# Whole pairs of one expert first, odd units behind, in the slot layout of two mixture-of-experts layers

## The edit

In the one-expert layers an expert's count of units is split into whole pairs and at most one odd unit. The slots now begin with the whole pairs of all experts, in expert order, and the odd units follow. As there are 32 units of tokens and 8 experts, at least 12 of the 20 pairs hold one expert; these 12 are compiled as `pure`: their W1 products are 256 columns wide, and their W2 products of one expert are grouped. The other eight keep one expert for each unit. The slot arithmetic is longer, and the table of experts by unit is found from 16 ends in place of 8. The diff also has parameters for laying a layer out in two halves (`halves`, `amid`), which every layer leaves at 1 and empty, and tables for them in the constants that are loaded (256 more columns). The two-expert layers keep their layout (`A == W`).

```diff
+        UNITS = T // P + E
+        PURE = T // P // 2 - E // 2
+        PAIRS = dict(moe0=UNITS // 2, moe2=UNITS // 2, moe3=-(-(2 * T // W + E - 1)), moe6=-(-(2 * T // W + E - 1)))
...
+            s["align"] = P if stage in PACKED else W
+            s["pure"] = [stage not in PACKED or t % (UNITS // 2) < PURE for t in range(n // 2)]
...
# TensorE, W1 products
-                    for j, (at, width) in zip(js, ((0, P), (P, P))) if K == 1 else ((0, (0, W)),):
+                    for j, (at, width) in ((0, (0, W)),) if s["pure"][t] else zip(js, ((0, P), (P, P))):
                         o = bank[1 + 2 * r + u // 2][:, W * (u % 2) + at:W * (u % 2) + at + width]
                         wh, wl = (w[:, ds(e[j] + P * u, P)] for w in (w1hf, w1lf))
                         xh_t, xl_t = xT[:, at:at + width], xT[:, W + at:W + at + width]
# TensorE, W2 products
-                    for group in [(j,) for j in js] if K == 1 else (js,):
+                    for group in (js,) if s["pure"][t] else [(j,) for j in js]:
...
# VectorE, slot arithmetic of a one-expert layer (`done` waits for the operation, `also` does not)
-            done(nc.vector.tensor_scalar(raw, bank[7][:, TOTAL:TOTAL + E], (A - 1) / 2, 1.0 / A, ALU.add, ALU.mult))
-            done(nc.vector.tensor_scalar(before, bank[7][:, WITHIN:WITHIN + E], -1.0, None, ALU.add))
-            done(nc.vector.tensor_scalar(whole, raw, ROUND, ROUND, ALU.add, ALU.subtract))
-            done(nc.vector.tensor_tensor_scan(upto, ones_f[:, 0:E], whole, 0.0, ALU.mult, ALU.add))
-            done(nc.vector.scalar_tensor_tensor(raw, whole, -float(A), before, ALU.mult, ALU.add))
-            done(nc.vector.scalar_tensor_tensor(base, upto, float(A), raw, ALU.mult, ALU.add))
-            done(nc.vector.tensor_tensor(rt[:, R_C, :]..., inc..., base..., ALU.add))
+                also(nc.vector.tensor_scalar(whole, total(H), (P - 1) / 2, 1.0 / P, ALU.add, ALU.mult))
+                also(nc.vector.tensor_scalar(wide, total(H), -0.5, 1.0 / W, ALU.add, ALU.mult))
+                done(nc.vector.tensor_scalar(before, within(H), -1.0, None, ALU.add))
+                also(nc.vector.tensor_scalar(whole, whole, ROUND, ROUND, ALU.add, ALU.subtract))
+                done(nc.vector.tensor_scalar(wide, wide, ROUND, ROUND, ALU.add, ALU.subtract))
+                also(nc.vector.scalar_tensor_tensor(first, wide, -float(W), before, ALU.mult, ALU.add))
+                also(nc.vector.tensor_tensor_scan(upto, reset[2][:, E:E + H * E], wide, 0.0, ALU.mult, ALU.add))
+                done(nc.vector.scalar_tensor_tensor(odd, wide, -2.0, whole, ALU.mult, ALU.add))
+                also(nc.vector.tensor_tensor(groups(rt[:, R_C, :]), groups(inc), over_tiles(first), ALU.add))
+                for h in range(H):
+                    also(nc.vector.tensor_scalar(by_half(ends)[:, h], by_half(upto)[:, h], float(W), float(P * UNITS * h),
+                                                 ALU.mult, ALU.add))
+                done(nc.vector.tensor_tensor_scan(upodd, reset[2][:, E:E + H * E], odd, 0.0, ALU.mult, ALU.add))
+                done(nc.vector.scalar_tensor_tensor(by_half(odd_ends), by_half(upodd), float(P), ..., ALU.mult, ALU.add))
+                done(nc.vector.tensor_tensor(shift, odd_ends, ends, ALU.subtract))
+                done(nc.vector.scalar_tensor_tensor(before..., by_half(odd), -float(P), by_half(shift), ALU.mult, ALU.add))
+                also(nc.vector.scalar_tensor_tensor(part(rt[:, R_A, :]), part(rt[:, R_C, :]), 0.0, before..., ALU.is_ge, ALU.mult))
+                done(nc.vector.tensor_tensor(groups(rt[:, R_C, :]), groups(rt[:, R_C, :]), over_tiles(ends), ALU.add))
+                done(nc.vector.tensor_tensor(rt[:, R_C, :], rt[:, R_C, :], rt[:, R_A, :], ALU.add))
...
-            done(nc.vector.tensor_scalar(end, upto, float(A), None, ALU.mult))
+            if A == W:
+                done(nc.vector.tensor_scalar(end, upto, float(A), None, ALU.mult))
...
# VectorE, expert of each unit: 40 x 8 comparisons before, 40 x 16 after
+                    also(nc.vector.tensor_tensor(compared..., first_slot[:, o]..., per_e[0:1, 8:10, E * h:E * (h + 1)]..., ALU.is_ge))
+                dve.wait_ge(chain, n)
+                done(nc.vector.tensor_reduce(sums[0], compared, AX, ALU.add))
+                done(nc.vector.tensor_scalar(sums[1], sums[0], float(E), -float(E), ALU.is_ge, ALU.mult))
+                done(nc.vector.tensor_tensor(sums[1], sums[0], sums[1], ALU.add))
+                done(nc.vector.tensor_scalar(sums[1], sums[1], float(E - 1), None, ALU.min))
```

More of the change, by code:

```diff
@@ L40 @@
 C_RESET = 520
[L41 removed]
+C_RESET2 = C_RESET + 256
+C_END = C_RESET2 + 256
 def program(nc, d, out):
@@ L156, in program @@
         lg_row = rt[:, 11, :]
-        small = sb("small", [P, 6, NT])
+        small = sb("small", [P, 7, NT])
         pT = rt[:, 10, :]
@@ L164, in program @@
         W = 2 * P
-        ALIGN = {1: P, 2: W}
-        PAIRS = {k: -(-(k * T // ALIGN[k] + E - 1) * ALIGN[k] // W) for k in ALIGN}
-        SLOT_TILES = {k: 2 * n for k, n in PAIRS.items()}
+        UNITS = T // P + E
+        PURE = T // P // 2 - E // 2
+        PAIRS = dict(moe0=UNITS // 2, moe2=UNITS // 2, moe3=-(-(2 * T // W + E - 1)), moe6=-(-(2 * T // W + E - 1)))
+        PACKED = ("moe0", "moe2")
         BODY = 8
-        AHEAD = 4
         YRING = 4
@@ L172, in program, with place @@
         PART = NT // 2
-        NSLOT = SLOT_TILES[2]
-        iotas_i = sb("iotas", [P, P * PART + NT], mybir.dt.uint16)
+        NSLOT = 2 * UNITS
+        iotas_i = sb("iotas", [P, P * PART + 2 * NT], mybir.dt.uint16)
         iotas = iotas_i[:].bitcast(F16)
         iota = iotas[:, 0:P * PART].rearrange("p (c t) -> p c t", t=PART)
-        token_no = iotas[:, P * PART:P * PART + NT]
+        token_no = {h: iotas[:, P * PART + NT * (h - 1):P * PART + NT * h] for h in (1, 2)}
+        STEPS = NT // B
+        HSTEPS = STEPS // 2
+        def place(s, t):
+            return t if s["halves"] == 1 else t % STEPS // HSTEPS * PART + t // STEPS * HSTEPS + t % HSTEPS
+        by_halves = lambda ap: ap.rearrange("p (n h j) -> p h n j", n=B, h=2)
         slot_i = sb("slot_i", [P, 2, NT], I32)
@@ L182, in program @@
         token = sb("token", [P, NSLOT], I32)
[L183 to L189, removed]
+        per_e = sb("per_e", [P, 10, 2 * E])
+        assert UNITS % BODY == 0 and UNITS >= PAIRS["moe3"]
+        starts = sb("starts", [1, 3, 2 * UNITS])
+        flat0 = rt[0:1, 0:5, :].rearrange("p a b -> p (a b)")
+        pair_e = sb("pair_e", [1, 2 * UNITS // BODY], I32)
         block = ctx.enter_context(nc.Block())
@@ L567, in program, with tiles_of, gathered_by, stored_by @@
         brought = [sem(f"brought{k}") for k in range(TOK)]
-        GATHERED, YSTORED, BROUGHT = [[0] for k in range(BODY)], [[0] for r in range(YRING)], [0]
+        GATHERED, YSTORED, BROUGHT = ([[0] for i in range(n)] for n in (BODY, YRING, TOK))
         xdram, ydram = {}, {}
-        def tiles_of(k, t):
-            return 2 if ALIGN[k] == W else min(2, T // P + E - 1 - 2 * t)
-        for name, k in (("moe0", 1), ("moe2", 1), ("moe3", 2), ("moe6", 2)):
+        def tiles_of(stage, t):
+            return 1 if stage in PACKED and t % (UNITS // 2) == UNITS // 2 - 1 else 2
+        def gathered_by(s, t):
+            return gathered[t % BODY], GATHERED[t % BODY][s["index"]] + \
+                sum(16 * tiles_of(s["stage"], u) for u in range(t % BODY, t + 1, BODY))
+        def stored_by(s, r, pairs):
+            return ystored[r], YSTORED[r][s["index"]] + 16 * len(range(r, pairs, YRING))
+        for name, k, ring in (("moe0", 1, TOK), ("moe2", 1, TOK), ("moe3", 2, TOK), ("moe6", 2, TOK)):
             xdram[name] = nc.dram_tensor(f"xrows_{name}", [T, k * P], F32 if k == 1 else BF16, kind="Internal").ap()
-            ydram[name] = nc.dram_tensor(f"y_{name}", [SLOT_TILES[k] * P, P], F32, kind="Internal").ap()
+            ydram[name] = nc.dram_tensor(f"y_{name}", [PAIRS[name] * W, P], F32, kind="Internal").ap()
             for i in range(BODY):
-                mine = [t for t in range(PAIRS[k]) if t % BODY == i]
-                GATHERED[i].append(GATHERED[i][-1] + sum(16 * tiles_of(k, t) for t in mine))
+                GATHERED[i].append(GATHERED[i][-1] + sum(16 * tiles_of(name, t) for t in range(i, PAIRS[name], BODY)))
             for i in range(YRING):
-                YSTORED[i].append(YSTORED[i][-1] + 16 * len(range(i, PAIRS[k], YRING)))
-            BROUGHT.append(BROUGHT[-1] + 16 * (k * NT // TOK))
+                YSTORED[i].append(YSTORED[i][-1] + 16 * len(range(i, PAIRS[name], YRING)))
+            for i in range(TOK):
+                BROUGHT[i].append(BROUGHT[i][-1] + 16 * len(range(i, k * NT, ring)) * (i < ring))
         xhl = arena[:, 0:4096].bitcast(BF16).rearrange("p (t c) -> p t c", c=2 * P)
@@ L656, in moe_tensor @@
                 pe.wait_ge(*s.at("onehot", q + 1))
+                h, n = q * H // (2 * K), tiles // H
                 for t in range(PART):
```

(151 more changed lines are left out.)

123 lines of the change are left out of this document (64 added, 59 removed).

## The program it belongs to

```python
x = x + 0.5 * L0_ffn(layernorm(x))     # moe0
x = x + L0_attn(layernorm(x))
x = x + 0.5 * L0_ffn(layernorm(x))     # moe2
x = x + 0.5 * L1_ffn(layernorm(x))     # moe3, two experts a token
x = x + L1_attn(layernorm(x))
x = x + 0.5 * L1_ffn(layernorm(x))     # moe6, two experts a token

def L0_ffn(x):                         # E = 8 experts, cap = T // E
    probs = softmax(xt @ Wg)
    ... # each expert takes its cap best tokens; a token goes to the best expert that took it,
    ... # or, if none did, to its own best: tok2exp
    for e in range(E):
        gate = where(tok2exp == e, weights, 0)
        out = out + gate[:, None] * (gelu(xt @ W1[e]) @ W2[e])      # 128 -> 256 -> 128
```

## Where the time went without the edit

| | |
|---|---|
| median of 3 runs | 1031.34 us (1030.8 to 1036.27) |
| profiled execution, its own time | 1032.14 us |
| its span | 1030.3 us |
| mean granted TensorE clock | 0.807 |
| PE busy (matmuls) | 623.7 us, 61% |
| DVE busy | 724.9 us, 70% |
| ACT busy | 516.2 us, 50% |
| POOL busy | 531.1 us, 52% |
| chain that ended last, by engine | PE 23%, DVE 19%, POOL 17%, issue 9% |

### Profiler output for the unedited kernel

How to read it: one execution, slowest core, us unless ns; L and a number is a source line. 1 busy time by engine, 2 the same in 40 slices (tenths; PEclk the granted TensorE clock), 3 DMA queues, 4 the chain that set the end, 5 groups by cost and what they waited for, 6 DMA issues and landing times.

```text
span 1030.3 us, 19468 instructions
## 1 busy us (share of the span) xinstructions
PE 623.7 (61%) x5805; PEld 512.5 (50%) x5812; DVE 724.9 (70%) x2251; ACT 516.2 (50%) x1099; POOL 531.1 (52%) x562
## 2 busy tenths in 40 slices
PE   7105962589841299264699980777773599994000
PEld 7003641268740166253599980345453489993000
DVE  6886676989988666579366674899987666673222
ACT  3611333767560044062499981687773099993000
POOL 0005757587200274661777776656122377772775
PEclk9999996699955599555699995799995599997555
DMA  9611432000020034221233341111001033352322
GB/s 298 179 28 39 102 70 54 23 4 2 1 62 21 18 89 88 54 80 41 57 95 94 91 64 52 44 37 39 24 22 40 19 79 94 95 84 55 84 73 72
DMA packets 82226, 66.08 MB, mean 64 GB/s; under 512 B 10650, under 2 KB 73754, under 8 KB 82130
## 3 DMA queue, kind: packets, MB, share of 16 engines
q0 software_dynamic: 13728, 28.02, 13.3%
q1 hardware_dynamic: 68402, 36.82, 12.2%
HBM read 38.85 MB, written 25.95 MB: 63 GB/s over the span
## 4 chain that ended last, share of the span: by engine, by line
PE 23%; DVE 19%; POOL 17%; issue 9%; ACT 3%; DMA 3%; POOLq 0%; DVEq 0%; ACTq 0%
POOL rt L1166 9%; POOL turned L1145 8%; PE bank L711 3%; PE bank L729 3%; PE bank L713 2%; PE bank L712 2%; PE bank L732 2%; PE bank L730 2%; DVE rt L892 2%; DMA turned<-xrows_moe,token 1%; DVE arena L1895 1%; DVE arena L1888 1%; PE bank L695 1%; DMA rt<-y_moe,slot_i 1%; PE bank L1664 1%
## 5 line engine op out<-in xcount | busy, mean ns | idle before, releaser
L1145 POOL DMA_INDIRECT turned<-xrows_moe,token x234 | 248.8, 1063 | 279.5 <-DVE token L985 209.1
L1166 POOL DMA_INDIRECT rt<-y_moe,slot_i x192 | 186.5, 972 | 121.9 <-issue 54.6
L1016 DVE TENSOR_TENSOR turned<-turned 128x1024 bf16<-128x1024 f32 (+1 forms) x118 | 125.9, 1067 | 54.3 <-ACT turned L790 49.9
L786 ACT ACTIVATE turned<-bank,b1T 128x256 f32<-128x256 f32 x312 | 122.5, 475 | 40.1 <-PE bank L713 39.9
L729 PE MATMUL bank<-w2h,turned 128*128 x780 | 137.5, 219 | 5.1 <-DVE turned L1016 4.7
L730 PE MATMUL bank<-w2h,turned 128*128 x780 | 137.6, 219 | 0.0
L1064 DVE SCALAR_TENSOR_TENSOR x<-rt,small,x 128x128 f32<-128x128 f32 x192 | 63.6, 349 | 102.5 <-DMA rt<-y_moe,slot_i 101.7
L711 PE MATMUL bank<-rt,w1h 128*128 128x256 bf16 (+1 forms) x468 | 124.3, 266 | 10.5 <-issue 6.1
L712 PE MATMUL bank<-rt,w1h 128*128 128x256 bf16 (+1 forms) x468 | 123.1, 263 | 0.0
L713 PE MATMUL bank<-rt,w1l 128*128 128x256 bf16 (+1 forms) x468 | 123.1, 263 | 0.0
L732 PE MATMUL bank<-w2l,turned 128*128 x780 | 119.7, 219 | 0.0
(11 more groups left out here) (304 smaller groups left out, 1625.4 us busy)
## 6 DMA issues: line engine op xcount, KB each, us to landing
y_moe<-arena SPq DMA_DIRECT2D x118, 128.0 KB
xrows_moe<-xn SPq DMA_DIRECT2D x8, 512.0 KB, 3.2
turned<-xrows_moe,token POOLq DMA_INDIRECT x234
rt<-y_moe,slot_i POOLq DMA_INDIRECT x192, 2.5
x<-in_x SPq DMA_DIRECT2D x4, 512.0 KB, 5.9
arena<-in_w SPq DMA_DIRECT2D x1, 2048.0 KB, 9.9
xn<-in_w SPq DMA_DIRECT2D x8, 256.0 KB, 4.6
xrows_moe<-arena SPq DMA_DIRECT2D x4, 512.0 KB, 3.3
```

The lines of the kernel that those rows point to most:

```text
L786: last = nc.scalar.activation(s["h32"][:, k % 2, o], bank[1 + 2 * (k % 2) + u // 2][:, W * (u % 2):W * (u % 2) + W], ACT.Gelu, bias=b1T[:, ...
L1016: nc.vector.tensor_tensor(s["hl16"][:, k % 4], s["h32"][:, r], s["hh"][:, k % 4], ALU.subtract)\
L1145: nc.gpsimd.indirect_dma_start(out=s["xs"][:, 2 * (t % BODY) + j], out_offset=None, in_=s["xdram"], in_offset=bass.IndirectOffsetOnAxis(ap ...
L1166: nc.gpsimd.indirect_dma_start(out=ytok[:, at % TOK], out_offset=None, in_=s["ydram"], in_offset=bass.IndirectOffsetOnAxis(ap=slot_i[:, k, ...
```

## On the chip

Slower: a run takes 0.59% more time than it did.

The changed kernel took 1039.61 us (median of 29 runs, 1034.59 to 1044.76), the kernel before 1033.2 us on the same chips (29 runs, 1029.09 to 1039.34). The ratio is 1.0059, 95% interval 1.0045 to 1.0073: about 6.1 us slower. The profiled execution took 1040.82 us, with a span of 1038.9 us and a mean granted clock of 0.802.

A forecast was written before the change was run, and what follows sets the result against it. One-expert loops were taken as fed by GpSimd's gathers at 2.5 us a pair, with TensorE running late. 1031.3 - 5.3 of recovered lag + 5.2 of slot arithmetic = 1031.2 us, no change, range 1027 to 1035.5.

The forecast's parts named there:

- What it adds, 2.6 us a layer, all on the path: Slot arithmetic before each one-expert layer's first gather: 1.7 us of steps and passes plus 0.9 for comparing 640 elements; 5.2 in all.
- The wide products save TensorE time: In 12 of 20 pairs, 6 wide matmuls replace 12: 0.75 us for about 1.2, so 5.4 us of TensorE time a layer.
- Gain: 5.3 us: Last transposes come about 2 us earlier in moe2 and 3.3 in moe0, with the tail behind them the same.
- a landing of 2.5 us: Time for gathered rows to arrive; with the pair ahead, it bounds how much of TensorE's lag is recovered.
- TensorE's lag: Last gather to its transpose in the one-expert layers: 132.8 to 140.5 in moe0, 399.4 to 405.7 in moe2; partly removable.
- GpSimd's pace stays: The 39 gathers of a one-expert loop keep 1.25 us a unit, 2.5 us a pair; only TensorE's lag can go.
- no stall in either layer: Reading of the kernel before: gathers of 0.95 us, each 0.30 us after the last, without stalls in both one-expert layers.
- level with GpSimd in the mixed pairs: In the last eight, mixed pairs, TensorE needs about 2.5 us a pair at full clock, as GpSimd does.
- The strongest way to slower: Lag not recovered, as late landings stay in the mixed pairs; only longer arithmetic left: 1036.5 us. Slower by over 0.5%: 0.11.

## Looking back

### Why the prediction was wrong

The prediction was 1031.2 us, no change, as 5.3 us of TensorE lag recovered against 5.2 us of added slot arithmetic. Measured was 1.0059 times the time before, about 6.1 us slower. The main cause is the slot arithmetic: it made the first gather of each of the two one-expert layers, moe0 and moe2, 2.66 us later, 5.3 us in all, and nothing paid for it. With arithmetic of about that length (2.76 us a layer) put alone into the kernel before, the ratio was 1.0064 (1.0046 to 1.0082).

**What it adds, 2.6 us a layer, all on the path: right.** 2.66 us measured in moe0, and the same in moe2. Steps of eight elements took 0.17 us, 256-element passes 0.42, and the comparison of 640 elements 0.81, where 0.47 + 0.34 had been reckoned.

**The wide products save TensorE time: right.** From a pair's first W1 product to its first W2 product it took about 0.7 us at full clock with six wide ones, where 0.75 had been estimated, against 1.2 with twelve narrow ones; TensorE was busy 14 us less over the span.

**"Gain: 5.3 us": the step that failed.** The loops, from first gather to last copy of results, went from 62.74 to 62.81 us in moe0 and from 61.01 to 61.98 in moe2. With all pairs made narrow again and the rest of the change kept, they took 62.81 and 61.04, and the kernel 1.0033 times the time before (1.0016 to 1.0051): the wide products brought nothing that the new form didn't lose. The 5.3 us were to come off the tails, from the last gather to the last copy of results, with the gathers as before. Measured in one trace of each kernel, the tails got 1.77 us shorter in the two layers together (13.85 to 12.47 and 12.70 to 12.31) and the gathers 2.81 us longer (48.89 to 50.34 and 48.31 to 49.67). Three terms under that gain were off.

First, the landing. The prediction bounded the last transposes by "a landing of 2.5 us", which the last gathers don't have. Many of their packets take about 1.5 us in place of 0.2 to 0.3, because all their slots are empty and empty slots read one same row; the last landed 5.1 to 5.4 us after it was issued even before the change (this distance is worked out from the packets, with their clock set by the transposes that waited for them). TensorE's lag was real: with rows of their own for the empty slots and all pairs narrow, the last transpose still came 6.97 and 6.31 us after the last gather. But of the 7.6 and 6.3 us between them before the change only what lay above the landing, some 2.2 and 1.2 us, could be recovered, and not 3.3 and 2. The change made the landing worse: whole pairs come first, so the nearly empty odd units stand together at the end, the last one landed some 5.6 us after its issue, and packets of over 1 us went from 32 to 73 in moe0. With rows of their own for the empty slots and the wide products kept, the slow packets vanished, the loops took 59.99 and 60.35 us, and the tails were 4.2 us shorter than before the change in place of 1.8. So the landing hid about 2.4 us of the 5.3.

Second, "GpSimd's pace stays" was wrong by 1.4 us a layer. A gather that starts 0.04 to 0.49 us behind VectorE's subtraction for the low halves of the gelu is held; in the loops of the two layers, in the six traces of this case, all 34 gathers of over 1.0 us, but for the first two of a loop, start so. Four that start 0.01 to 0.03 us behind it took the usual 0.94 to 0.95, and the subtraction took 0.73 to 0.75 us in place of 0.68. This is the changed kernel's timeline: the gather at 113.37 starts 0.08 us behind the subtraction and takes 1.42 us, the one after it 0.94.

```profile
113.29 0.68 DVE L1108 TENSOR_TENSOR turned<-turned 128x512 bf16<-128x512 f32 x1
...
113.37 1.42 POOL L1255 DMA_INDIRECT turned<-xrows_moe,token  x1 [0.30 <-issue]
...
115.09 0.94 POOL L1255 DMA_INDIRECT turned<-xrows_moe,token  x1 [0.31 <-issue]
```

It happened before too, where the prediction read "no stall in either layer", longest at 377.5, where it took 1.46 us:

```profile
377.49 0.68 DVE L1016 TENSOR_TENSOR turned<-turned 128x512 bf16<-128x512 f32 x1
377.53 1.46 POOL L1145 DMA_INDIRECT turned<-xrows_moe,token  x1 [0.30 <-issue]
```

There were one and two such gathers in the two layers before, five and five after, and the time over 0.945 us a gather rose from 1.40 to 2.85 and from 0.81 to 2.17. How often it happens goes by how VectorE's work falls against the gathers; with longer arithmetic put alone into the kernel before it was 2.03 and 1.68, so it is not the wide products alone. Held time isn't lost in full where TensorE is late, as it catches up meanwhile: in that run the gathers took 0.64 and 0.86 us longer and the tails 0.61 and 0.39 less. The Trainium skill (SBUF — State Buffer, the section "SBUF: two separate sides") says that VectorE and GpSimd share a pair of ports, that one of them can lock the other out of it, and that GpSimd, locked out, can't write the descriptors of its DMAs; it names VectorE operations in a two-port mode, and, against GpSimd work that reads SBUF, those with two inputs in SBUF, as this subtraction has. The trace agrees that the gather is held: a gather 0.08 us behind the 0.68 us subtraction takes 0.48 us more, and one 0.37 us behind it, at 110.22, takes 0.19 more.

Third, TensorE was not level with GpSimd in the mixed pairs. Four pairs before the change take 10.65 us, 2.66 a pair, since every fourth pair stops about 0.6 us ahead of its W1 products, where the packed experts of eight units are read; GpSimd issues a pair in 2.5. In eight mixed pairs TensorE falls back by some 1.3 us (8 x 0.16, an estimate) from whatever was recovered. The two transposes are four pairs apart, in the timeline before:

```profile
127.20 0.41 PE L690 MATMUL bank<-consts,turned 128*128 128x128 f32 x2
...
137.85 0.41 PE L690 MATMUL bank<-consts,turned 128*128 128x128 f32 x2
```

**The strongest way to slower was the one that came.** It was told as 1036.5 us, the lag not recovered and only the arithmetic left, for the reason that a late landing in the mixed pairs stays. That reason came true in part; the held gathers weren't in it. It was given too little weight beside a gain that had been read from an end-to-end distance.

What stays open: the 2.4 us of the landing are from one trace of each kernel, and the held gathers and the mixed pairs were not tried by themselves. TensorE's clock also fell to half for three stretches of 3.4 us of moe0's loop after the change; it isn't needed for the outcome, as the loop of moe2, at full clock behind its first 16 us, got no shorter either. And the price of the arithmetic isn't sharp: with all pairs narrow, the same arithmetic and loops as long as before, the kernel took only 3.4 us more than before (1.7 to 5.3), so that the wide products may even have cost some 2.7 us where a gain was forecast; the two intervals overlap.

### What to carry to other kernels

Before a faster engine is credited with its lag, split the lag: follow one late item back to its issue and to its landing, in the stretch where the end is set, and see whether the last ones land as the middle ones do. Code that packs work so that the regular parts come first gathers the irregular parts (here nearly empty units, whose empty slots all read one row) at the end, where nothing hides them. Work ahead of the first gather delays the whole loop, and nothing here absorbed it: 5.5 us put in cost 6.6, with an interval from 4.7 to 8.5.

### What the runs showed of the hardware

Gathers whose slots all read one DRAM row are slow: of the 624 packets of 4 KB in a layer's gathers, 20 to 73 took over 1 us, with a median, by layer and trace, of 1.3 to 1.6 us against the usual 0.2 to 0.3, and none did once the rows were spread.

TensorE's granted clock fell in moe0 after the wide products had left it waiting. In each answer by stretches the columns are length, busy us with the count, granted clock, DMA share and GB/s. In moe0 before, TensorE was busy for 40.32 of 43 us and the clock stayed at full (2.4 GHz):

```profile
104.00:147.00 43.00, 40.32 (x423) 1.00 0.43 92
```

After, two lulls in the rows' arrival were each followed by a stretch at half (1.2 GHz), and the one at 136 to 140 us, where TensorE had the slow landings to wait for, by 0.61 in the tail, where the end is set:

```profile
104.00:106.00 2.00, 0.59 (x3) 0.90 0.53 137
106.00:108.00 2.00, 2.00 (x15) 0.50 0.12 35
...
114.00:116.00 2.00, 0.44 (x2) 0.96 0.42 122
116.00:118.00 2.00, 1.66 (x10) 0.50 0.14 41
...
136.00:140.00 4.00, 2.56 (x25) 0.97 0.87 63
140.00:144.00 4.00, 4.00 (x40) 0.61 0.62 84
```

With spread rows and the same wide products the clock stayed at full through this loop, though TensorE waited there too:

```profile
107.00:117.00 10.00, 7.33 (x86) 1.00 0.39 105
117.00:127.00 10.00, 7.24 (x83) 1.00 0.41 107
127.00:137.00 10.00, 9.00 (x101) 1.00 0.35 95
137.00:148.00 11.00, 9.88 (x108) 1.00 0.24 68
```

The Trainium skill (TensorE: Matmul & The Clock Gate, the section "HAM oscillation — how this bites in real kernels") tells of a kernel whose TensorE waits for DMA between short bursts and starts each burst at half clock. The trace agrees: 0.44 us of work in 114 to 116 us, and then 0.50 of full clock from 116 to 118. Not every wait does it: in moe2 TensorE waited 2.72 us ahead of the transposes at 383.72 and 2.78 ahead of those at 397.28, and the granted clock was 1.00 from 380 to 400 us.
